# Where the running maxima of the next heads stand among the scores and values of a causal attention

## The chip, the cores and the metric

The kernel runs on one core of one Trainium2 chip. The metric is the time of one execution in device microseconds (us), and the median over runs is compared. The profiles are one execution each, taken by the hardware profiler. A change of less than 0.3% of this kernel's time can't be told from none.

## What is computed

A transformer layer with modulation: layer norm, causal attention with rotary embedding over 16 heads of 8 dimensions on 4 sequences of 1024 tokens, a residual, a second layer norm, and a mixture of 8 experts of which each token takes two. All of it is in 32-bit floating point. The part that the change touches is the attention:

```python
scores = jnp.einsum('bnqh,bnkh->bnqk', q, k) / scale
causal = jnp.tril(jnp.ones((l, l), bool))
scores = jnp.where(causal, scores, jnp.finfo(scores.dtype).min)
attn = jax.nn.softmax(scores, axis=-1)
ctx = jnp.einsum('bnqk,bnkh->bnqh', attn, v)
```

## The kernel before

Each engine has its list of instructions, written out by hand; an engine executes its list in order, and semaphores tie the lists together. First come norm, projections and rotation, then the attention, then the second norm, the router and the experts. The change lies in the attention alone.

The attention goes through 16 *units* of four heads (one sequence has four). Queries are taken in two chunks of 512 columns, keys in blocks of 128. A unit has twelve *key steps*, 0 to 11: steps 0 to 3 are chunk 0 with key blocks 0 to 3, all on the diagonal, so that 512, 384, 256 and 128 columns are left; steps 4 to 7 are chunk 1 with the full blocks 0 to 3 (512 columns each); steps 8 to 11 are chunk 1 with its diagonal blocks (512, 384, 256, 128).

A step's scores are made in pairs of matmuls that fill two of three PSUM banks. Steps with 512 or 384 columns have four single heads, so two pairs, the *first* and the *second*; the narrower ones have one pair, with two heads in a bank (`score`, L1044). ScalarE takes the exponential of each bank (`exp`, L571) into a buffer `probs` in SBUF, with room for three steps; GpSimd zeroes the upper half of diagonal blocks (L452). A pair may be written when the bank of its second half has been read, that is when the first exponential of the pair ahead has ended. Two steps behind the scores, TensorE weighs the values with the probabilities and adds the result up in a bank of its own (`weigh_values`, L1022; four heads side by side). At the end of a chunk ScalarE copies that bank (L579).

For the exponential, the row maximum of each query must be known before the unit's scores are made. While unit u is scored, TensorE therefore makes plain scores of unit u+1 a second time in the other orientation, with queries on partitions (`max_piece`, L986, and L992 for a mask on diagonal blocks), and VectorE reduces them to maxima (`reduce_piece`, L755). A unit has 20 such pieces, here *max 0* to *max 19*. Each fills a pair of banks, of which there are two, used in turn. The same two pairs also serve two other things, each twice a unit: the maxima turned to rows (`turn_neg`, L1000; VectorE copies them at L776 and a DMA adds them to the queries), and the copied sums of a chunk turned back to tokens (`turn_context`, L1007; VectorE divides them at L783 and L785). All these are *fillings*, in one order, `PLACE`, which both engines keep. The rule of the two pairs is in `bank_of`: a filling may start when the one two places ahead of it has been read.

```python
def bank_of(place):
    if place >= 2:
        pe.wait_ge(S["emptied"], place - 1)
    return B_MAX + 2 * (place % 2)
```

Which fillings stand at which place among scores and values is decided by `vector_banks`, ahead of the run: it estimates the time of each *slot* and a cost of each piece, spreads the pieces evenly over the estimated time of a unit, and gives a table `FILLS` from slot to fillings. VectorE goes through the same table. Before, a step had four slots: first pair, slot 0, values (`VALUES_SLOT`), slot 1, second pair, slot 2, slot 3.

Of the kernel before, what the change touches and what calls it, by code (L numbers as in the profile page):

```python
# [30 lines left out]
CH = 512  # L31
NCH = B * L // CH
NB = L // P
CB = CH // P
G = 4
UNITS = B * NH // G
# [5 lines left out]
BUFS = 3  # L42
# [13 lines left out]
def key_steps():  # L56

    out = []
    for c in range(2):
        for kb in range(CB * (c + 1)):  # L60
            out.append((c, kb, max(0, kb - CB * c) * P))
    return out


KEYS = key_steps()
NQ = len(KEYS)
# [3 lines left out]
def score_items():  # L70

    out, begin = [], []
    for q, (_, _, off) in enumerate(KEYS):
        begin.append(len(out))
        out += [(q, hs) for hs in (((0, 1), (2, 3)) if 2 * (CH - off) <= CH else ((0,), (2,), (1,), (3,)))]
    return out, begin + [len(out)]


ITEMS, FIRST_ITEM = score_items()
NI = len(ITEMS)  # L80
SLOTS = G * NQ
VALUES_SLOT = 1
CTX_AT = [CB * G + 2, SLOTS + 2]


def max_pieces():

    def of(qb, c0, w, part):
        banks = [((0, 1), (2, 3))] if 2 * w <= CH else [((0,), (2,)), ((1,), (3,))]
        return [(b, qb, c0, w, part) for b in banks]  # L90

    out = []
    for qb in range(CB):
        out += of(qb, 0, (qb + 1) * P, 2)
    first = len(out)
    for qb in range(CB, NB):
        out += of(qb, CH, (qb - CB + 1) * P, 1) + of(qb, 0, CH, 0)
    return out, first


PIECES, FIRST_CHUNK_PIECES = max_pieces()
NP = len(PIECES)
NEG0_AT = FIRST_CHUNK_PIECES + 3
NEG1_AT = 3
EARLY = 3 * G
PIECE, NEG, CTX = "piece", "neg", "ctx"


def vector_banks():

    step = [(CH - KEYS[(q + 2) % NQ][2]) * G for q in range(NQ)]
    time = [(step[n // G] + 200 * (FIRST_ITEM[n // G + 1] - FIRST_ITEM[n // G])) / G for n in range(SLOTS)]
    cost = [150 + 2 * w * len(banks[0]) for banks, _, _, w, _ in PIECES]
    fills, place = {}, {}

    def fill(slot, kind, unit, which):
        place[kind, unit, which] = len(place)  # L120
        fills.setdefault(slot, []).append((kind, unit, which))

    def piece(slot, v, m):
        if m == NEG0_AT:
            fill(slot, NEG, v, 0)
        if m == NEG1_AT and v:
            fill(slot, NEG, v - 1, 1)
        fill(slot, PIECE, v, m)

    for m in range(NP):  # L130
        piece(-1, 0, m)
    begins = [(v, m, v + sum(cost[:m]) / sum(cost) - sum(time[SLOTS - EARLY:]) / sum(time))
              for v in range(1, UNITS) for m in range(NP)]
    i = 0
    while begins[i][2] < 1:
        piece(-1, *begins[i][:2])
        i += 1
    for s in range(SLOTS * UNITS):
        u, n = divmod(s, SLOTS)
        now = u + 1 + sum(time[:n + 1]) / sum(time)  # L140
        while i < len(begins) and begins[i][2] < now:
            piece(s, *begins[i][:2])
            i += 1
        if s == SLOTS * (UNITS - 1) - G:
            fill(s, NEG, UNITS - 1, 1)
        for c in range(2):
            if s >= CTX_AT[c] and (s - CTX_AT[c]) % SLOTS == 0:
                fill(s, CTX, (s - CTX_AT[c]) // SLOTS, c)
    fill(SLOTS * UNITS, CTX, UNITS - 1, 1)
    assert i == len(begins) and len(place) == UNITS * (NP + 4)  # L150
    return fills, place


FILLS, PLACE = vector_banks()


def build(nc, x, w_in5, cols_in, bv, wo, wgT, w1T, w3T, w2T, cT, wmod,
# [6 lines left out]
    with ExitStack() as ctx:  # L164
# [31 lines left out]
        def region(*tenants):  # L196

            out, sizes = {}, []
            for t in tenants:
                stack = ExitStack()  # L200
                sizes.append((sum(int(np.prod(s[1:])) * (2 if d == BF16 else 4) for _, s, d in t), t))
                for name, shape, dt in t:
                    out[name] = sb(name, shape, dt, stack)
                stack.close()
            most = max(s for s, _ in sizes)
            sb(f"region_{len(regions)}", [P, most // 4])
            regions.append(most)
            return out
# [718 lines left out]
        def _(pe):  # L927
# [45 lines left out]
            def max_piece(v, m):  # L973

                banks, qb, c0, w, part = PIECES[m]
                k = v % BUFS
                if m == 0:
                    pe.wait_ge(qk_loaded[k], 16 * UNIT_DMAS * (v // BUFS + 1))
                bank = bank_of(PLACE[PIECE, v, m])
                heads, first = len(banks[0]), banks[0][0]  # L980

                def rows(n):
                    return slice(PAIR * n, PAIR * (n + 1))

                for n in range(2):
                    last = mm(ps[:, bank + n, 0:heads * w], q_s[k][rows(n), qb * P:(qb + 1) * P],  # L986
                              k_s[k][rows(n), first:first + heads, c0:c0 + w], start=True, stop=True)
                if part:
                    for part_rows, keys in enumerate((P, PAIR)):
                        for n in range(2):  # L990
                            half, dst = rows(n), ps[:, bank + n, 0:heads * w].rearrange("p (h w) -> p h w", h=heads)
                            last = mm(dst[:, :, w - keys:], identb[half, part_rows, :],  # L992
                                      maskb[half, part_rows, P - keys:].unsqueeze(1).broadcast_to([PAIR, heads, keys]),
                                      start=False, stop=True, skip_group_check=True)
                last.then_inc(S["filled"], 1)

            def turn_neg(v, c):
                bank = bank_of(PLACE[NEG, v, c])
                pe.wait_ge(S["neg_lo"], 2 * v + (c + 1))
                tp(ps[0:G * 2 * CB, bank, 0:P], neg_split[:, c].rearrange("p h s q -> p (h s q)").bitcast(F32), identf[:]  # L1000
                   ).then_inc(S["filled"], 1)

            def turn_context(u, c):
                bank = bank_of(PLACE[CTX, u, c])
                pe.wait_ge(S["ctx_evac"], 2 * u + (c + 1))
                for a in range(CB):
                    last = tp(ps[:, bank, a * P:(a + 1) * P], cat[:, c, a * P:(a + 1) * P], identf[:])  # L1007
                last.then_inc(S["filled"], 1)
# [19 lines left out]
            def score(u, q, j):  # L1028

                c, kb, off = KEYS[q]  # L1030
                k, w, n = u % BUFS, CH - off, FIRST_ITEM[q] + j
                if j % 2 or n >= FIRST_ITEM[q + 1]:
                    return
                if kb == j == 0:
                    pe.wait_ge(neg_loaded[c], 16 * NEG_DMAS * (u + 1))
                at = NI * u + n
                if at + 1 >= SCORE_RING:
                    pe.wait_ge(S["score_banks_free"], at + 2 - SCORE_RING)
                heads = len(ITEMS[n][1])
                for i in range(heads):  # L1040
                    for bank in range(2):
                        h = ITEMS[n + bank][1][i]
                        rows = slice(PAIR * (h // 2), PAIR * (h // 2 + 1))
                        last = mm(ps[:, (at + bank) % SCORE_RING, i * w:(i + 1) * w],  # L1044
                                  k_s[k][rows, h % 2, kb * P:(kb + 1) * P],
                                  q_s[k][rows, c * CH + off:(c + 1) * CH], start=True, stop=True)
                        if i == heads - 1:
                            last.then_inc(S["scores_ready"], 1)

            def fill_banks(slot):  # L1050
                for kind, u, which in FILLS.get(slot, ()):
                    if kind == PIECE:
                        max_piece(u, which)
                    elif kind == NEG:
                        turn_neg(u, which)
                    else:
                        turn_context(u, which)
# [2 lines left out]
            pe.wait_ge(S["rope_read"], 4 * B + START)  # L1060
            fill_banks(-1)
            for g in range(NQ * UNITS + 2):
                for j in range(G):
                    if g < NQ * UNITS:
                        score(*divmod(g, NQ), j)
                    if g >= 2:
                        if j == VALUES_SLOT:
                            weigh_values(*divmod(g - 2, NQ))
                        fill_banks(G * (g - 2) + j)
            fill_banks(SLOTS * UNITS)  # L1070


# [157 lines left out]
```

## Time and profile before

| | |
|---|---|
| median of 3 runs | 974.5 us (974.26 to 976.88) |
| profiled execution | 972.87 us, of it the span from first to last instruction 970.8 |
| attention, first to last exponential | 109.4 to 594.6 us |
| TensorE matmuls busy | 812.1 us, 84% |
| VectorE busy | 704.5 us, 73% |
| ScalarE busy | 531.8 us, 55% |
| GpSimd busy | 369.0 us, 38% |

The busy shares are means over the whole run; for a change in the attention the busy times of one unit there count. A start that comes close behind another says that TensorE streams; an idle time in brackets with a releaser says that it waited.

### The profile page before, as it was taken

The numbers are of one execution on the slowest core, as the hardware profiler recorded it, in microseconds if no ns is written. First come the engines' busy times: TensorE is split into PE (matmuls) and PEld (weight loads), VectorE is DVE, ScalarE is ACT, GpSimd is POOL, SyncE is SP. The second block draws the span as 40 slices with busy tenths as digits, with TensorE's granted clock in tenths as the row PEclk, the third lists the DMA queues.
The fourth block names the chain that finished last, engine by engine and source line by source line (L and its number), as shares of the span: only waits on it lengthen the run. The fifth ranks groups of instructions, "written<-read, shape, count | busy, mean of one in ns | idle before, by whom it ended". The sixth has DMA issues, their size and how long they took to land.

```text
span 970.8 us, 15704 instructions
## 1 busy us (share of the span) xinstructions
PE 812.1 (84%) x5406; PEld 471.0 (49%) x5406; DVE 704.5 (73%) x1136; ACT 531.8 (55%) x1002; POOL 369.0 (38%) x382
## 2 busy tenths in 40 slices
PE   4767788889888898888988887665799999999997
PEld 3433333333333333333333333444578778778775
DVE  4868688788887878788878731786577777777776
ACT  3221267666776667666667675242355555555553
POOL 3674111122111221112111122743566666667664
PEclk9987599999999999999999999775799999999999
DMA  6486401111011110111001000000512222222210
GB/s 202 145 248 195 151 16 36 36 36 36 2 36 36 37 29 8 36 37 36 22 16 37 3 2 1 1 0 5 127 55 79 65 69 66 70 65 65 72 36 11
DMA packets 33257, 54.03 MB, mean 56 GB/s; under 512 B 4784, under 2 KB 14640, under 8 KB 32688
## 3 DMA queue, kind: packets, MB, share of 16 engines
q1 hardware_dynamic: 31312, 50.48, 18.4%
q10 hardware_dynamic: 1888, 2.80, 0.9%
q8 instruction: 35, 0.57, 0.2%
q14 instruction: 22, 0.18, 0.1%
HBM read 37.40 MB, written 15.34 MB: 54 GB/s over the span
## 4 chain that ended last, share of the span: by engine, by line
PE 41%; POOL 18%; issue 14%; DVE 14%; ACT 8%; DMA 2%; SPq 2%; ACTq 1%; POOLq 0%; DVEq 0%
POOL gw_f L513 16%; PE ps L1022 14%; PE ps L1044 11%; DVE neg L755 9%; PE ps L986 8%; ACT probs L571 6%; PE ps L992 2%; PE ps L1007 1%; DMA k_split<-qk_lo 1%; SPq L328 1%; DVE xn L291 1%; PE ps L957 1%; ACT k L534 1%; DMA beforej<-in_before 1%; PE ps L1102 1%
## 5 line engine op out<-in xcount | busy, mean ns | idle before, releaser
L755 DVE TENSOR_REDUCE neg<-ps 128x2 f32<-128x1024 f32 (+2 forms) x320 | 351.5, 1117 | 97.5 <-PE ps L992 60.3
L571 ACT ACTIVATE probs<-ps 128x512 f32<-128x512 f32 (+2 forms) x640 | 320.4, 555 | 178.5 <-PE ps L1044 172.1
L452 POOL TENSOR_SCALAR_AFFINE_SELECT probs<-probs 128x512 f32<-128x512 f32 x128 | 81.2, 634 | 422.7 <-ACT probs L571 422.7
L513 POOL TENSOR_TENSOR gw_f<-g_f,wb 128x512 f32<-128x512 f32 x128 | 187.5, 1480 | 105.5 <-DVE g_f L887 92.3
L1044 PE MATMUL ps<-q,k 64*128 64x512 f32 (+3 forms) x768 | 150.4, 416 | 44.6 <-ACT probs L571 44.2
L986 PE MATMUL ps<-k,q 64*128 64x512 f32 (+2 forms) x640 | 145.5, 451 | 29.6 <-DVE neg L755 27.0
L1022 PE MATMUL ps<-probs,v_unit 128*32 128x512 f32 (+3 forms) x1536 | 168.0, 510 | 0.4 <-POOL probs L452 0.2
L892 DVE TENSOR_TENSOR g_lo<-gw_f,g_hi 128x512 fp32r<-128x512 f32 x128 | 117.1, 915 | 57.4 <-ACT g_hi L638 57.0
L1044 PEld LDWEIGHTS ps<-q,k 64*128 64x128 f32 x768 | 69.0, 190 | 127.7 <-ACT probs L571 120.6
L638 ACT ACTIVATE g_hi<-gw_f 128x512 fp32r<-128x512 f32 x128 | 80.9, 632 | 77.5 <-POOL gw_f L513 70.7
L986 PEld LDWEIGHTS ps<-k,q 64*128 64x128 f32 x640 | 63.0, 193 | 110.5 <-DVE neg L755 55.8
L634 ACT ACTIVATE s_f<-ps 128x512 f32<-128x512 f32 x128 | 75.8, 592 | 62.8 <-PE ps L1135 62.8
L887 DVE TENSOR_TENSOR g_f<-ps,s_f 128x512 f32<-128x512 f32 x128 | 87.5, 684 | 24.5 <-ACT s_f L634 23.1
L1133 PE MATMUL ps<-h_hi,w_hi 128*128 (+1 forms) x256 | 101.7, 397 | 1.7 <-DVE g_f L887 1.2
L1134 PE MATMUL ps<-h_lo,w_hi 128*128 (+1 forms) x256 | 101.3, 396 | 0.0
L1135 PE MATMUL ps<-h_hi,w_lo 128*128 (+1 forms) x256 | 101.1, 395 | 0.0
L1144 PE MATMUL ps<-g_hi,w_hi 128*128 128x512 f32 x128 | 51.6, 403 | 8.2 <-DVE g_lo L892 8.1
L992 PE MATMUL ps<-maskb,identb 64*128 64x128 bf16 (+2 forms) x768 | 57.2, 229 | 0.0
L1133 PEld LDWEIGHTS ps<-h_hi,w_hi 128*128 128x128 f32 x256 | 49.0, 191 | 12.4 <-DVE g_f L887 1.4
L1135 PEld LDWEIGHTS ps<-h_hi,w_lo 128*128 128x128 f32 x256 | 49.1, 192 | 10.5
L1134 PEld LDWEIGHTS ps<-h_lo,w_hi 128*128 128x128 f32 x256 | 49.1, 192 | 10.3
L1146 PE MATMUL ps<-g_hi,w_lo 128*128 128x512 f32 x128 | 50.4, 394 | 0.0
(109 smaller groups left out, 738.7 us busy)
## 6 DMA issues: line engine op xcount, KB each, us to landing
wb<-expert_w SPq DMA_DIRECT2D x64, 256.0 KB, 3.2
q<-q_split SPq DMA_DIRECT2D x64, 104.0 KB
k<-k_split SPq DMA_DIRECT2D x64, 96.0 KB
q_split<-qk_hi SPq DMA_DIRECT2D x16, 256.0 KB, 3.2
k_split<-qk_hi SPq DMA_DIRECT2D x16, 256.0 KB, 3.4
x_sb<-in_x SPq DMA_DIRECT2D x4, 512.0 KB, 4.9
q_split<-qk_lo SPq DMA_DIRECT2D x8, 256.0 KB, 3.4
k_split<-qk_lo SPq DMA_DIRECT2D x8, 256.0 KB, 3.5
```

The lines of the kernel that those rows point to most:

```text
L452: nc.gpsimd.affine_select(out=tile, in_=tile, compare_op=ALU.is_ge, fill=0.0, base=0, pattern=[[0, G], [1, P]], channel_multiplier=-1).the ...
L513: nc.gpsimd.tensor_tensor(gw_f[:, f % AHEAD, :], g_f[:, f % AHEAD, :], wb[:, f // 2, :], ALU.mult).then_inc(S["gw_done"], 1)
L571: nc.scalar.activation(probs[:, q % BUFS, heads[0]:heads[-1] + 1, off:], ps[:, at % SCORE_RING, 0:len(heads) * (CH - off)].rearrange("p (h ...
L755: nc.vector.tensor_reduce(dst, src, axis=X, op=ALU.max, negate=True).then_inc(S["emptied"], 1)
L887: nc.vector.tensor_tensor(g_f[:, f % AHEAD, :], ps[:, 2 * (f % 2) + 1, :], s_f[:, f % AHEAD, :], ALU.mult).then_inc(S["g_done"], 1)
L892: nc.vector.tensor_tensor(g_lo[:, f % AHEAD, :], gw_f[:, f % AHEAD, :], g_hi[:, f % AHEAD, :].bitcast(F32), ALU.subtract).then_inc(S["glo_ ...
L986: last = mm(ps[:, bank + n, 0:heads * w], q_s[k][rows(n), qb * P:(qb + 1) * P], k_s[k][rows(n), first:first + heads, c0:c0 + w], start=Tru ...
L1022: last = mm(ps[32 * h:32 * h + 32, B_CTX, off:], v_unit[:, u % BUFS, kb, h, :], probs[:, q % BUFS, h, off:], start=kb == 0, stop=kb == CB ...
L1044: last = mm(ps[:, (at + bank) % SCORE_RING, i * w:(i + 1) * w], k_s[k][rows, h % 2, kb * P:(kb + 1) * P], q_s[k][rows, c * CH + off:(c + 1 ...
L1133: mm(bank, hi[:, fs], h2_hi[:, tok], start=True, stop=False)
L1134: mm(bank, hi[:, fs], h2_lo[:, tok], start=False, stop=False)
L1135: last = mm(bank, lo[:, fs], h2_hi[:, tok], start=False, stop=True)
```

## The change

Each step now has two slots in place of four. The order in a step is: first pair, values, slot 0, second pair, slot 1; and `SHARE` gives slot 1 the whole estimated time of the step, so that all maxima fall into slot 1, behind the second pair (behind the values where a step has no second pair). The place of the context turn is slot 1 of the same steps. The estimate of a step's time and the costs are new, and the turned maxima (`NEG`) are counted in them as work of 350 of its units. What is computed, the number of instructions, the number of bank pairs and the order of the fillings up to two swaps are as before.

```diff
-SLOTS = G * NQ
-VALUES_SLOT = 1
-CTX_AT = [CB * G + 2, SLOTS + 2]
+HALVES = 2
+SLOTS = HALVES * NQ
+CTX_AT = [HALVES * CB + 1, SLOTS + 1]
...
+SHARE = (0.0, 1.0)
...
-    step = [(CH - KEYS[(q + 2) % NQ][2]) * G for q in range(NQ)]
-    time = [(step[n // G] + 200 * (FIRST_ITEM[n // G + 1] - FIRST_ITEM[n // G])) / G for n in range(SLOTS)]
-    cost = [150 + 2 * w * len(banks[0]) for banks, _, _, w, _ in PIECES]
...
+    time = [step_time(n // HALVES) * SHARE[n % HALVES] for n in range(SLOTS)]
...
             def score(u, q, j):
 
                 c, kb, off = KEYS[q]
-                k, w, n = u % BUFS, CH - off, FIRST_ITEM[q] + j
-                if j % 2 or n >= FIRST_ITEM[q + 1]:
+                k, w, n = u % BUFS, CH - off, FIRST_ITEM[q] + 2 * j
+                if n >= FIRST_ITEM[q + 1]:
                     return
...
             for g in range(NQ * UNITS + 2):
-                for j in range(G):
+                for half in range(HALVES):
                     if g < NQ * UNITS:
-                        score(*divmod(g, NQ), j)
+                        score(*divmod(g, NQ), half)
                     if g >= 2:
-                        if j == VALUES_SLOT:
+                        if half == 0:
                             weigh_values(*divmod(g - 2, NQ))
-                        fill_banks(G * (g - 2) + j)
+                        fill_banks(HALVES * (g - 2) + half)
```

The two tables give for a unit in the middle of the attention this place to each filling, named by the step whose scores are made there (the values are those of two steps before):

| step | before: behind first pair, behind values, behind second pair | after: behind second pair (or values) |
|---|---|---|
| 0 | -, max 2, turned maxima and max 3 | max 2, turned maxima, max 3 |
| 1 | -, max 4, - | max 4 |
| 2 | max 5, context and max 6, - | max 5, max 6, context |
| 3 | -, max 7, - | max 7, max 8 |
| 4 | -, max 8, turned maxima and max 9 | turned maxima, max 9 |
| 5 | -, -, max 10 | max 10, max 11 |
| 6 | max 11, -, max 12 and context | max 12, max 13, context |
| 7 | max 13, max 14, max 15 | max 14, max 15 |
| 8 | -, max 16, max 17 | max 16 |
| 9 | -, -, max 18 | max 17, max 18 |
| 10 | max 19, -, - | max 19 |
| 11 | max 0, max 1, - | max 0, max 1 |

The instruction lists of TensorE show it as follows. `ps<-q,k` is a score pair (x4 with two heads in a bank), `ps<-probs,v_unit` the values, `ps<-k,q` a maximum with its masks `ps<-maskb,identb`, `ps<-identf,cat` a context turn. The lines of the changed kernel are 16 higher (L1060 is L1044 of before).

TensorE in step 2, before, from its score pair to that of step 3:

```order
L1044 MATMUL ps<-q,k 128x256 x4
L986 MATMUL ps<-k,q 128x512 x2
L992 MATMUL ps<-maskb,identb 128x128 x2
L992 MATMUL ps<-maskb,identb 128x64 x2
L1022 MATMUL ps<-probs,v_unit 32x512 x4
L1007 MATMUL ps<-identf,cat 128x128 x4
L986 MATMUL ps<-k,q 128x256 x2
L992 MATMUL ps<-maskb,identb 128x256 x2
L992 MATMUL ps<-maskb,identb 128x2x64 x2
L1044 MATMUL ps<-q,k 128x128 x4
```

The same place in the changed kernel:

```order
L1060 MATMUL ps<-q,k 128x256 x4
L1038 MATMUL ps<-probs,v_unit 32x512 x4
L1002 MATMUL ps<-k,q 128x512 x2
L1008 MATMUL ps<-maskb,identb 128x128 x2
L1008 MATMUL ps<-maskb,identb 128x64 x2
L1002 MATMUL ps<-k,q 128x256 x2
L1008 MATMUL ps<-maskb,identb 128x256 x2
L1008 MATMUL ps<-maskb,identb 128x2x64 x2
L1023 MATMUL ps<-identf,cat 128x128 x4
L1060 MATMUL ps<-q,k 128x128 x4
```

The context turn has gone from its place ahead of max 6 to the end, behind max 5 and max 6, and no values stand between the three.

TensorE in step 6, before, from its first pair to that of step 7:

```order
L1044 MATMUL ps<-q,k 128x512 x2
L986 MATMUL ps<-k,q 128x512 x2
L1022 MATMUL ps<-probs,v_unit 32x512 x4
L1044 MATMUL ps<-q,k 128x512 x2
L986 MATMUL ps<-k,q 128x384 x2
L992 MATMUL ps<-maskb,identb 128x128 x2
L992 MATMUL ps<-maskb,identb 128x64 x2
L1007 MATMUL ps<-identf,cat 128x128 x4
L1044 MATMUL ps<-q,k 128x512 x2
```

The same place in the changed kernel:

```order
L1060 MATMUL ps<-q,k 128x512 x2
L1038 MATMUL ps<-probs,v_unit 32x512 x4
L1060 MATMUL ps<-q,k 128x512 x2
L1002 MATMUL ps<-k,q 128x384 x2
L1008 MATMUL ps<-maskb,identb 128x128 x2
L1008 MATMUL ps<-maskb,identb 128x64 x2
L1002 MATMUL ps<-k,q 128x384 x2
L1008 MATMUL ps<-maskb,identb 128x128 x2
L1008 MATMUL ps<-maskb,identb 128x64 x2
L1023 MATMUL ps<-identf,cat 128x128 x4
L1060 MATMUL ps<-q,k 128x512 x2
```

Max 11, which was behind the first pair, has gone to step 5, and max 13 has come in from step 7, between max 12 and the context turn.

TensorE in step 8, before, from its first pair to that of step 9:

```order
L1044 MATMUL ps<-q,k 128x512 x2
L1022 MATMUL ps<-probs,v_unit 32x512 x4
L986 MATMUL ps<-k,q 128x512 x2
L992 MATMUL ps<-maskb,identb 128x128 x2
L992 MATMUL ps<-maskb,identb 128x64 x2
L1044 MATMUL ps<-q,k 128x512 x2
L986 MATMUL ps<-k,q 128x512 x2
L992 MATMUL ps<-maskb,identb 128x128 x2
L992 MATMUL ps<-maskb,identb 128x64 x2
L1044 MATMUL ps<-q,k 128x384 x2
```

The same place in the changed kernel:

```order
L1060 MATMUL ps<-q,k 128x512 x2
L1038 MATMUL ps<-probs,v_unit 32x512 x4
L1060 MATMUL ps<-q,k 128x512 x2
L1002 MATMUL ps<-k,q 128x512 x2
L1008 MATMUL ps<-maskb,identb 128x128 x2
L1008 MATMUL ps<-maskb,identb 128x64 x2
L1060 MATMUL ps<-q,k 128x384 x2
```

Max 16 has gone from ahead of the second pair to behind it, and max 17 to step 9.

## Rows read from the trace of the kernel before

**Rows 1.** Two units: window, its length, busy times (instructions), granted clock, DMA share, GB/s.

```profile
341.70:371.98 30.28, 26.33 (x244) 11.34 (x244) 24.34 (x32) 20.78 (x43) 5.42 (x9) 1.00 0.12 29
...
371.98:403.68 31.70, 27.75 (x244) 11.66 (x244) 24.38 (x32) 20.78 (x43) 5.42 (x9) 0.95 0.11 28
```

**Rows 2.** Groups by line: instructions, busy and mean ns, idle before and releasers.

```profile
L1044 PE MATMUL ps<-q,k 64*128 64x512 f32 (+3 forms) x768 | 150.4, 416 | 44.6 <-ACT probs L571 44.2
...
L1007 PE MATMUL ps<-identf,cat 128*128 128x128 f32 x128 | 21.4, 291 | 0.8 <-ACT cat L579 0.8
```

**Rows 3.** TensorE in time: start, length, instruction (L1044 scores, L986 maxima), idle before.

```profile
341.70 0.50 PE L1044 MATMUL ps<-q,k 64*128 64x512 f32 x2
...
345.14 0.49 PE L1044 MATMUL ps<-q,k 64*128 64x512 f32 x2 [0.45 <-ACT probs L571]
...
346.56 0.50 PE L986 MATMUL ps<-k,q 64*128 64x512 f32 x2
...
347.00 0.47 PE L1044 MATMUL ps<-q,k 64*128 64x512 f32 x2
...
348.16 0.45 PE L1044 MATMUL ps<-q,k 64*128 64x384 f32 x2 [0.34 <-ACT probs L571]
...
354.20 0.47 PE L1044 MATMUL ps<-q,k 64*128 64x512 f32 x2
...
356.77 0.44 PE L986 MATMUL ps<-k,q 64*128 64x384 f32 x2 [0.53 <-DVE neg L755]
...
357.15 0.42 PE L1044 MATMUL ps<-q,k 64*128 64x384 f32 x2
...
359.30 0.50 PE L1044 MATMUL ps<-q,k 64*128 64x256 f32 x4 [0.58 <-ACT probs L571]
359.63 0.40 PE L986 MATMUL ps<-k,q 64*128 64x512 f32 x2
...
361.06 0.66 PE L1007 MATMUL ps<-identf,cat 128*128 128x128 f32 x4
...
361.65 0.39 PE L986 MATMUL ps<-k,q 64*128 64x256 f32 x2
...
362.02 0.42 PE L1044 MATMUL ps<-q,k 64*128 64x128 f32 x4
...
363.15 0.50 PE L986 MATMUL ps<-k,q 64*128 64x512 f32 x2
...
366.20 0.50 PE L986 MATMUL ps<-k,q 64*128 64x512 f32 x2 [0.88 <-DVE neg L755]
...
369.03 0.50 PE L1044 MATMUL ps<-q,k 64*128 64x512 f32 x2 [0.45 <-ACT probs L571]
...
371.02 0.34 PE L986 MATMUL ps<-k,q 64*128 64x384 f32 x2
...
371.98 0.50 PE L1044 MATMUL ps<-q,k 64*128 64x512 f32 x2
```

**Rows 4.** TensorE in the last unit, which has no maxima; L1022 are the values.

```profile
584.83 0.50 PE L1044 MATMUL ps<-q,k 64*128 64x512 f32 x2
585.25 1.06 PE L1022 MATMUL ps<-probs,v_unit 128*32 128x512 f32 x8
586.25 0.51 PE L1044 MATMUL ps<-q,k 64*128 64x512 f32 x2
587.44 0.50 PE L1044 MATMUL ps<-q,k 64*128 64x512 f32 x2 [0.68 <-ACT probs L571]
```

**Rows 5.** VectorE's reduces in the unit of rows 3; x2 are two in succession.

```profile
347.20 2.36 DVE L755 TENSOR_REDUCE neg<-ps 128x2 f32<-128x1024 f32 x2 [0.58 <-PE ps L992]
...
360.17 1.23 DVE L755 TENSOR_REDUCE neg<-ps 128x2 f32<-128x1024 f32 x1 [0.44 <-PE ps L992]
...
363.70 2.45 DVE L755 TENSOR_REDUCE neg<-ps 128x2 f32<-128x1024 f32 x2 [0.57 <-PE ps L986]
...
371.51 0.96 DVE L755 TENSOR_REDUCE neg<-ps 128x2 f32<-128x768 f32 x1 [0.47 <-PE ps L992]
```

More of the change, by code:

```diff
@@ L104, with columns, step_time @@
 NEG1_AT = 3
-EARLY = 3 * G
+EARLY = 3 * HALVES
 PIECE, NEG, CTX = "piece", "neg", "ctx"
+SHARE = (0.0, 1.0)
 def vector_banks():
-    step = [(CH - KEYS[(q + 2) % NQ][2]) * G for q in range(NQ)]
-    time = [(step[n // G] + 200 * (FIRST_ITEM[n // G + 1] - FIRST_ITEM[n // G])) / G for n in range(SLOTS)]
-    cost = [150 + 2 * w * len(banks[0]) for banks, _, _, w, _ in PIECES]
+    def columns(q):
+        return CH - KEYS[q % NQ][2]
+    def step_time(q):
+        s, v = columns(q + 2), columns(q)
+        exps = 0.84 * G * s + 170 * len(range(FIRST_ITEM[(q + 2) % NQ], FIRST_ITEM[(q + 2) % NQ + 1]))
+        scores, values = (0.57 * s + 370 if s > CH // 2 else 400), 1.66 * v + 145
+        return max(exps, 1.45 * (scores + values))
+    time = [step_time(n // HALVES) * SHARE[n % HALVES] for n in range(SLOTS)]
+    events = []
+    for m, (banks, _, _, w, _) in enumerate(PIECES):
+        if m == NEG1_AT:
+            events.append((NEG, 1, 350))
+        if m == NEG0_AT:
+            events.append((NEG, 0, 350))
+        events.append((PIECE, m, 150 + 2 * w * len(banks[0])))
+    cost = [t for _, _, t in events]
     fills, place = {}, {}
@@ L121, in fill, with event @@
         fills.setdefault(slot, []).append((kind, unit, which))
[L123 to L133, printed above, removed]
+    def event(slot, v, kind, which):
+        before = int((kind, which) == (NEG, 1))
+        if v >= before:
+            fill(slot, kind, v - before, which)
+    for kind, which, _ in events:
+        event(-1, 0, kind, which)
+    begins = [(v + sum(cost[:m]) / sum(cost) - sum(time[SLOTS - EARLY:]) / sum(time), v, kind, which)
+              for v in range(1, UNITS) for m, (kind, which, _) in enumerate(events)]
     i = 0
-    while begins[i][2] < 1:
-        piece(-1, *begins[i][:2])
+    while begins[i][0] < 1:
+        event(-1, *begins[i][1:])
         i += 1
@@ L140, in vector_banks @@
         now = u + 1 + sum(time[:n + 1]) / sum(time)
-        while i < len(begins) and begins[i][2] < now:
-            piece(s, *begins[i][:2])
+        while i < len(begins) and begins[i][0] < now:
+            event(s, *begins[i][1:])
             i += 1
-        if s == SLOTS * (UNITS - 1) - G:
+        if s == SLOTS * (UNITS - 1) - HALVES:
             fill(s, NEG, UNITS - 1, 1)
```

## Prediction

> **What bounds the kernel now.** I read the page's groups first, then one unit of the attention stage on TensorE and VectorE in order of time, then the unit that has no maxima left. Between 128.5 and 556.5 us fourteen units follow each other, each with the same twelve key steps; eleven of them like the one from 341.70, in 30.28 us at a granted clock of 1.00, and three like the one from 371.98, in about 31.7 at 0.95 [rows 1]. In a unit of 30.28 us TensorE is busy 26.33, VectorE 24.34, ScalarE 20.78: none is full. What sets the time is TensorE's fixed order, in which everything behind a waiting instruction waits too. It waits for two things: scores for the exponential that frees their bank (44.2 us over the run [rows 2]), and fillings of the two bank pairs for the reduce that empties them, as 0.53 us at 356.77 and 0.88 us at 366.20 [rows 3]. A third filling needs the first one read, since there are two pairs of banks.
>
> Steps are measured below from the first score pair of one step to that of the next. From [rows 3], in the unit from 341.70 to 371.98: step 7 takes 3.44 us (341.70 to 345.14), step 8 3.02 (to 348.16), steps 9 to 11 together 6.04 (to 354.20), step 0 of the next unit 2.95 (to 357.15), step 1 2.15 (to 359.30), step 2 2.72 (to 362.02), steps 3 to 5 7.01 (to 369.03), step 6 2.95 (to 371.98). They add up to 30.28.
>
> **What the change gains: steps 7 and 8.** In step 8 the second score pair stands behind the weighing and maximum 16: the first pair starts at 345.14, maximum 16 at 346.56, the second pair at 347.00, 1.86 us after the first, and the next step 1.16 us later [rows 3]. Step 7 has max 13, the weighing and max 14 there. In the new order only the weighing stands between the pairs. The last unit, which has no maxima, runs exactly that order: pair at 584.83, weighing 585.25, second pair 586.25, next step 587.44 [rows 4]. So such a step takes 2.61 us, of which 1.19 is the chain from a pair through its first exponential to the pair that takes its bank. The fillings that now follow the second pair, two of 0.33 (359.30 to 359.63 is a comparable issue [rows 3]), fit under that 1.19 where their banks are free. Steps 7 and 8: from 6.46 to 5.22, **-1.24 us** a unit.
>
> **What it costs: three fillings in a row.** Three steps now issue three fillings with nothing between, and the third must wait until the first has been reduced. Before, a weighing of about 1.0 us or a score pair lay between them.
> - Step 2: max 5, max 6, context. The weighing starts 0.42 after the pair and takes 1.00 [rows 4]; max 5 then needs 0.64 from its issue to its reduce (346.56 on TensorE [rows 3], 347.20 on VectorE [rows 5], also behind a weighing), 1.23 of reduce (360.17 [rows 5]) and 0.05 back (the reduces from 363.70 last 2.45, to 366.15 [rows 5]; the filling starts at 366.20 [rows 3]); the context turn 0.59 (361.06 to 361.65 [rows 3]). Sum 3.93 for 2.72: **+1.21**. The wait itself is 1.92 less the issue of max 5 (0.44, as 346.56 to 347.00) and max 6 (0.37, as 361.65 to 362.02 [rows 3]): 1.11.
> - Step 6: max 12, max 13, context. 0.42 + 1.00 for the weighing, 0.33 for the second pair, 0.49 to the reduce of 384 columns (371.02 [rows 3] to 371.51 [rows 5]), 0.96 of it, 0.05 back, 0.59 context: 3.84 for 2.95, **+0.89**. The wait is 1.50 less two issues of about 0.4: 0.70.
> - Step 0: max 2, maxima turned, max 3. The second pair cannot start before 1.19 after the first (bank); 0.33, then 0.49 + 0.96 + 0.05 until max 2 is emptied, 0.38 for max 3 (356.77 to 357.15 [rows 3]): 3.40 for 2.95, **+0.45**. The wait is again 1.50 less two issues of about 0.4: 0.70, where 0.53 was before.
> Behind each wait stand the next step's scores, so ScalarE runs dry and the time is exposed whole.
>
> **The other steps.** Steps 3 to 5: max 7 is issued at 363.15 behind the weighing, as it will be after, and its and max 8's reduces end 3.0 us later (363.70 + 2.45 [rows 5]); max 9 waits for that at 366.20 [rows 3]. Issuing max 8 earlier doesn't end it sooner: **0**. Steps 9 to 11: max 17, 18 and 19 are reduced in a row and max 1 waits for the third. From the pair of step 9: 0.42 + 1.00 + 0.33, 0.54 to the reduce (359.63 [rows 3] to 360.17 [rows 5]), three reduces of 1.22 (half of 2.45 [rows 5]), 0.05, 0.44 for max 1: 6.44 for 6.04, **+0.40**; if the exponentials of narrower steps let the weighing start 0.1 sooner, +0.3. I take 0.3. Step 1 is two chains through exponentials before and after: 0. VectorE, ScalarE and GpSimd do the same work as before, and no DMA moves past another: SyncE and GpSimd execute the same list.
>
> **Sum.** -1.24 + 1.21 + 0.89 + 0.45 + 0.30 = +1.61 us a unit, 31.9 for 30.28. Fourteen units of this kind: the first lacks the context filling in step 2 (about -1), the fifteenth runs only the steps up to 10 with maxima (about +1), so 14 x 1.61 = 22.5. The last unit has no maxima and the same order: 0. The profiled execution took 972.87; 972.9 + 22.5 = 995.4. The median of the runs is 974.5, 1.6 above it: **997 us**.
>
> **Bounds.** No row shows three fillings with nothing between them. The nearest are the two waits with one pair or one turn between, 0.53 and 0.88. If each of the three waits is only 0.53, they are 1.59 in place of 1.11 + 0.70 + 0.70 = 2.51, the unit loses 0.69, and the median is 974.5 + 9.7 = 984. If each is 1.11 (3.33 together), the unit loses 2.43: 1009. I take the worked-out ones, since their parts are all measured.
>
> **Rivals.** (a) *Faster.* The steps with three fillings cost nothing: VectorE empties the first while TensorE issues the second, as would be if its reduce started with the first matmul and there were slack behind it. Then the gain of steps 7 and 8 stays without the 2.51, and without the 0.3 of steps 9 to 11: 1.61 - 2.51 - 0.30 = -1.20 a unit, 14 x 1.20 = 17 less, 958. For it speaks that TensorE's work would fit (26.33 us). The point that decides is where the three waits come to 2.51 - 1.61 = 0.90 together, 0.30 each; the smallest such wait now is 0.53, and it has work in between. 9%.
> (b) *No change.* The waits come to about 0.90, because the maxima further back have been read by then and exponentials would have held the scores anyway: within 972 to 977. 8%. Within 0.3% (2.9 us) is about what a measurement of this kernel can't tell from no change.
> (c) *The clock falls in every unit.* Now three units of fourteen run at a mean granted clock of 0.95 and take 31.70 where 30.28 is usual, 1.42 us more [rows 1]: part of the unit at 1.2 GHz, the rest at 2.4. The 0.88 wait at 366.20 [rows 3] lies in a unit at 1.00, so such a wait alone does not bring the fall. With longer waits in three steps it could fall in all: eleven more falls of 1.42 are 15.6 us, 1013 in all. 15%. It may as well fall nowhere, 4 us less; both lie in the range.
> The Trainium skill (TensorE: Matmul & The Clock Gate, section "A second HAM failure mode: psum-queue depth-cycling") has such a case: a kernel that goes round its PSUM banks pauses TensorE briefly and often between groups of matmuls, and the clock swings between its two levels. By that rule the time would be (c)'s; the trace so far bears it out in three units of fourteen.
>
> **Chances and range.** My forecast, slower, 984 to 1009, has 68%; (c) 15%, (b) 8%, (a) 9%. The range 983 to 1013 takes in the forecast with its bounds and (c), and leaves out (a) and (b), 17%, and little else. Faster by over 0.3%: 0.09; within: 0.08; slower: 0.83.
>
> **What would show it.** In the changed kernel's trace: steps 7 and 8 at 2.6 us each; the context turns, which wait 0.8 us over the whole run now [rows 2], waiting for VectorE some 1.1 and 0.7 us, 14 to 15 times each, about 26 us; step 0 at 3.4 with max 3 waiting 0.7; unit 31.9. TensorE busy per unit about unchanged. I am wrong if the context turns wait under 10 us in all, if steps 7 and 8 still take 3 us (then some wait of the second pair was not the filling ahead of it), or if more than a few units show 0.95 in the clock.

## The result and the profile after

Four executions of the changed kernel took 1000.74, 989.53, 1003.08 and 1005.99 us, median 1001.9, and those of before on the same chip 975.7. The ratio is 1.023 with a 95% interval of 1.0176 to 1.0284: 2.3% slower. The ratio leaves the longest run of the changed kernel out. The profile belongs to the run of 1000.74 (span 998.6).

The executions of the changed kernel differ more than those of before do, so the profile is read in two parts: the unit at full clock, and how many units are not at full clock. First TensorE's groups of the changed kernel (scores L1060, maxima L1002, context turns L1023; columns as in [rows 2]):

```profile
L1060 PE MATMUL ps<-q,k 64*128 64x512 f32 (+3 forms) x768 | 155.6, 430 | 33.5 <-ACT probs L587 30.0
L1002 PE MATMUL ps<-k,q 64*128 64x512 f32 (+2 forms) x640 | 135.6, 451 | 27.9 <-DVE neg L771 26.2 <-issue 1.5
...
L1023 PE MATMUL ps<-identf,cat 128*128 128x128 f32 x128 | 21.9, 296 | 24.0 <-DVE neg L771 23.2 <-ACT cat L595 0.8
```

The scores wait 30.0 us for exponentials, where they waited 44.2. The context turns wait 23.2 us for VectorE's reduces, where they had waited 0.8 in all, for ScalarE [rows 2]. Gain and cost show in two lines.

Three units of the changed kernel, from step 0 to step 0 (columns as in [rows 1]):

```profile
270.01:302.88 32.87, 28.14 (x248) 11.91 (x244) 23.71 (x32) 20.78 (x42) 5.42 (x9) 0.95 0.11 27
302.88:334.73 31.85, 26.81 (x250) 11.53 (x244) 23.72 (x32) 20.77 (x42) 5.42 (x9) 1.00 0.12 28
334.73:367.89 33.16, 28.20 (x248) 11.86 (x244) 23.71 (x32) 20.88 (x42) 5.42 (x9) 0.95 0.11 26
```

At a granted clock of 1.00 a unit takes 31.85 us, where it took 30.28 [rows 1]; TensorE, VectorE and ScalarE are about as busy as before. Units at 0.95 take 32.9 to 33.2. In this profile eight of fourteen units (counted from step 7 to step 7, from 128.5 us on) are longer than 31.9 us, one of them, around 480 us, by 3.0; before there were three.

TensorE in the unit at full clock, its steps and the three fillings in a row; these rows answer to [rows 3] and [rows 4]:

```profile
302.88 0.47 PE L1060 MATMUL ps<-q,k 64*128 64x512 f32 x2
...
305.88 0.44 PE L1002 MATMUL ps<-k,q 64*128 64x384 f32 x2 [0.81 <-DVE neg L771]
...
306.25 0.42 PE L1060 MATMUL ps<-q,k 64*128 64x384 f32 x2
...
308.26 0.50 PE L1060 MATMUL ps<-q,k 64*128 64x256 f32 x4 [0.25 <-ACT probs L587]
308.85 1.07 PE L1038 MATMUL ps<-probs,v_unit 128*32 128x512 f32 x8
309.84 0.50 PE L1002 MATMUL ps<-k,q 64*128 64x512 f32 x2
...
310.28 0.36 PE L1002 MATMUL ps<-k,q 64*128 64x256 f32 x2
...
311.77 0.66 PE L1023 MATMUL ps<-identf,cat 128*128 128x128 f32 x4 [0.94 <-DVE neg L771]
312.36 0.44 PE L1060 MATMUL ps<-q,k 64*128 64x128 f32 x4
...
319.29 0.49 PE L1060 MATMUL ps<-q,k 64*128 64x512 f32 x2 [0.23 <-ACT probs L587]
...
320.87 0.50 PE L1060 MATMUL ps<-q,k 64*128 64x512 f32 x2
321.20 0.34 PE L1002 MATMUL ps<-k,q 64*128 64x384 f32 x2
...
321.48 0.42 PE L1002 MATMUL ps<-k,q 64*128 64x384 f32 x2
...
322.70 0.66 PE L1023 MATMUL ps<-identf,cat 128*128 128x128 f32 x4 [0.70 <-DVE neg L771]
323.28 0.50 PE L1060 MATMUL ps<-q,k 64*128 64x512 f32 x2
...
325.89 0.50 PE L1060 MATMUL ps<-q,k 64*128 64x512 f32 x2 [0.22 <-ACT probs L587]
...
328.50 0.44 PE L1060 MATMUL ps<-q,k 64*128 64x384 f32 x2 [0.35 <-ACT probs L587]
...
334.73 0.48 PE L1060 MATMUL ps<-q,k 64*128 64x512 f32 x2
```

VectorE in the same unit, with the reduces that two of the context turns wait for (answers to [rows 5]):

```profile
310.49 1.23 DVE L771 TENSOR_REDUCE neg<-ps 128x2 f32<-128x1024 f32 x1 [1.20 <-PE ps L1008]
...
321.68 1.82 DVE L771 TENSOR_REDUCE neg<-ps 128x2 f32<-128x768 f32 x2 [0.45 <-PE ps L1008]
```

Step 2 runs from 308.26 to 312.36. Max 5 is issued at 309.84 and max 6 at 310.28; the reduce of max 5 runs from 310.49 to 311.72, and the context turn starts at 311.77 after 0.94 us of idle time. Step 6 (319.29 to 323.28) has the same with max 12 at 321.20: max 13 follows at 321.48, the first of the two reduces that start at 321.68 takes about 0.91, and the turn goes at 322.70 after 0.70. In step 0 (302.88 to 306.25) max 3 waits 0.81 at 305.88. Steps 7 and 8, from 323.28 over 325.89 to 328.50, take 2.61 each, as in the last unit of before [rows 4].

Step by step, from the starts of the first pairs in a unit at full clock (us):

| step | before | predicted | after |
|---|---|---|---|
| 0 | 2.95 | 3.40 | 3.37 |
| 1 | 2.15 | 2.15 | 2.01 |
| 2 | 2.72 | 3.93 | 4.10 |
| 3 to 5 | 7.01 | 7.01 | 6.93 |
| 6 | 2.95 | 3.84 | 3.99 |
| 7 and 8 | 6.46 | 5.22 | 5.22 |
| 9 to 11 | 6.04 | 6.34 | 6.23 |
| unit | 30.28 | 31.89 | 31.85 |

### The profile page after: what moved, and what is told of

Same layout as the page of the kernel before. It is cut to its first block, busy times and chain, and to the rows that moved or that the text cites. A ratio compares the mean times of both kernels' runs of the same rounds, so it can differ in the third digit from the quotient of the medians.

```text
span 998.6 us, 15704 instructions
## 1 busy us (share of the span) xinstructions
PE 830.2 (83%) x5406; PEld 478.7 (48%) x5406; DVE 695.0 (70%) x1136; ACT 532.3 (53%) x1002; POOL 369.1 (37%) x382
## 4 chain that ended last, share of the span: by engine, by line
PE 41%; POOL 17%; issue 15%; DVE 14%; ACT 8%; DMA 2%; SPq 2%; ACTq 1%; POOLq 0%; DVEq 0%
POOL gw_f L529 16%; PE ps L1038 13%; PE ps L1060 13%; DVE neg L771 9%; PE ps L1002 7%; ACT probs L587 7%; PE ps L1023 2%; PE ps L1008 2%; PE ps L1118 1%; DMA k_split<-qk_lo 1%; SPq L344 1%; PE ps L1110 1%; PE ps L973 1%; DMA beforej<-in_before 1%; ACT g_hi L654 1%
## 5 line engine op out<-in xcount | busy, mean ns | idle before, releaser
L771 DVE TENSOR_REDUCE neg<-ps 128x2 f32<-128x1024 f32 (+2 forms) x320 | 346.4, 1114 | 136.7 <-PE ps L1008 91.0
L1060 PE MATMUL ps<-q,k 64*128 64x512 f32 (+3 forms) x768 | 155.6, 430 | 33.5 <-ACT probs L587 30.0
L1038 PE MATMUL ps<-probs,v_unit 128*32 128x512 f32 (+3 forms) x1536 | 172.2, 522 | 2.1 <-POOL probs L468 0.2
L1002 PE MATMUL ps<-k,q 64*128 64x512 f32 (+2 forms) x640 | 135.6, 451 | 27.9 <-DVE neg L771 26.2
L1060 PEld LDWEIGHTS ps<-q,k 64*128 64x128 f32 x768 | 70.8, 192 | 146.4 <-ACT probs L587 138.3
L1002 PEld LDWEIGHTS ps<-k,q 64*128 64x128 f32 x640 | 63.3, 198 | 95.3 <-DVE neg L771 60.7
L1038 PEld LDWEIGHTS ps<-probs,v_unit 128*32 128x32 f32 x1536 | 31.5, 109 | 42.7 <-issue 26.1
```

The source lines that it names most:

```text
L771: nc.vector.tensor_reduce(dst, src, axis=X, op=ALU.max, negate=True).then_inc(S["emptied"], 1)
L1038: last = mm(ps[32 * h:32 * h + 32, B_CTX, off:], v_unit[:, u % BUFS, kb, h, :], probs[:, q % BUFS, h, off:], start=kb == 0, stop=kb == CB ...
```

## The experiments

Theory: the wait for the reduce of the first of three fillings in a row is the loss, and the second pair freed of fillings ahead of it is the gain. Rivals: the loss is TensorE's clock; or TensorE loses the time on issuing. "Unit" below is the usual length of a unit at full clock. A *fall* is a unit that is longer than that by over 0.5 us; the falls are counted in the one execution of each kernel that was profiled.

| kernel | median us | ratio to before (95%) | unit us | falls in fourteen units of the profile |
|---|---|---|---|---|
| before | 973.96 to 975.92 | | 30.28 | 3 |
| changed | 1001.91 | 1.023 (1.018 to 1.028) | 31.85 | 8 |
| context ahead | 986.03 (974.04 to 996.68) | no interval | 30.37 | 3 |
| short reduces | 974.48 | 1.000 (0.998 to 1.002) | 30.51 | 2 |
| one three in a row | 997.80 | 1.024 (1.020 to 1.027) | 31.66 | 6 |
| pairs only | 966.30 | 0.991 (0.988 to 0.995) | 29.80 | 2 |
| matmuls repeated | 991.69 | 1.016 (1.011 to 1.020) | 31.85 | 0 |
| max 19 behind values | 960.51 | 0.985 (0.980 to 0.989) | 29.39 | 2 |
| turned maxima early | 943.63 | 0.966 (0.960 to 0.971) | 28.10 | 0 |
| max 5 early | 934.86 | 0.958 (0.954 to 0.963) | 27.90 | 0 |

**The context turn ahead of the second pair.**

```diff
-CTX_AT = [HALVES * CB + 1, SLOTS + 1]
+CTX_AT = [HALVES * CB, SLOTS]
```

> The changed kernel with one thing moved: the context turn stands directly behind the values, ahead of the second score pair, so that no step has max, max, context in a row. Theory (the third filling waits for the reduce of the first): the waits of 0.94 and 0.70 us ahead of the context turns go. Step 6 then is 0.58 + 1.00 + 0.59 + 1.19 = 3.36 us for 4.00. Step 2 falls from 4.09 to about 3.0, but max 9 in step 4 still waits for the reduces of max 5 to 8, which start only about 0.5 earlier, so steps 2 to 4 together gain about 0.45. Unit 30.75 for 31.85, 14 units 15 us less, about 985 us for 1000, with the clock as in the changed kernel. Rival 1 (the loss is the clock falling more often, 1.2 in place of 2.4 GHz for some us): the time falls only as far as the falls become fewer, at most some 5 us, and the unit at full clock stays at 31.85. Rival 2 (TensorE loses the time on issuing, not waiting): no change.

TensorE of this kernel in steps 2 to 6:

```profile
269.44 0.66 PE L1023 MATMUL ps<-identf,cat 128*128 128x128 f32 x4
270.02 0.50 PE L1002 MATMUL ps<-k,q 64*128 64x512 f32 x2
...
272.97 0.50 PE L1002 MATMUL ps<-k,q 64*128 64x512 f32 x2 [0.20 <-DVE neg L771]
...
279.65 0.66 PE L1023 MATMUL ps<-identf,cat 128*128 128x128 f32 x4
```

The context turns at 269.44 and 279.65 have no idle time before them. Step 6 takes 3.34 us (expected 3.36), steps 2 to 4 gain 0.8 together, not 0.45, although a wait of 0.20 appears at max 8 (272.97). The unit is 30.37, back where it was before. Rivals 1 and 2 wanted 31.85. The times spread over 974 to 997 us: granted clocks of 0.936 and 0.936 go with 974 and 977, and 0.917 and 0.914 with 995 and 997. So the same program loses 20 us in some executions and not in others, at an unchanged order; the profile is that of 974, and where the others lose it is not on record. The median of 986 lies between the two groups, and that it agrees with the expected 985 is chance. The unit is what decides here, and it came out lower than expected (30.75).

**Shorter reduces for the first of three.**

```diff
+                w = w // 2 if v and m in (2, 5, 12) else w
                 dst = neg[:, part, banks[0][0]::G // 2 if n == 1 else 1, qb % CB].rearrange("p (b j) -> p b j", j=n)
                 src = ps[:, bank_of(at):bank_of(at) + 2, 0:n * w].rearrange("p b (j w) -> p b j w", j=n)
```

> The changed kernel, in which the reduces of max 2, 5 and 12 read only the first half of their columns (the rest of these maxima is left out). They are the first of the three fillings in a row. Theory: the third filling waits for that reduce, so the wait shrinks by what the reduce gets shorter: max 5 from 1.23 to about 0.69, max 2 and 12 from 0.96 to about 0.55. 0.54 + 0.41 + 0.41 = 1.36 us a unit, 19 us in all: 981 for 1000. Rivals (the clock, or issuing): the unit at full clock stays at 31.85 and the time within 5 us.

VectorE's reduce of max 5 in this kernel:

```profile
269.52 0.69 DVE L772 TENSOR_REDUCE neg<-ps 128x2 f32<-128x512 f32 x1 [1.20 <-PE ps L1009]
```

TensorE's context turns of steps 2 and 6 in the same unit (L1024):

```profile
270.27 0.65 PE L1024 MATMUL ps<-identf,cat 128*128 128x128 f32 x4 [0.41 <-DVE neg L772]
...
280.80 0.66 PE L1024 MATMUL ps<-identf,cat 128*128 128x128 f32 x4 [0.31 <-DVE neg L772]
```

The kernel leaves the second half of these columns out. The reduce of max 5 lasts 0.69 for 1.23; the wait ahead of the context turn falls by the same, from 0.94 to 0.41, and the other from 0.70 to 0.31. Steps 0, 2 and 6 take 2.97, 3.55 and 3.60, 1.34 less together (1.36 expected). This is the most direct evidence: nothing but the length of three reduces was changed, and TensorE got it back whole. The median is 7 us below the expected 981; the profile has six falls fewer than that of the changed kernel, which at some 1.4 us each is about that.

**One three in a row, in the old order.** From here on the table of the kernel before is kept and single fillings are moved by a list of their slots (four to a step as before; slot 0 is the first of step 2, `3 * G + 3` the last of step 5). The order of fillings follows the slots. The function that sorts the fillings anew by this list is not shown.

```diff
+MOVED = {(PIECE, 5): 1, (PIECE, 6): 3, (CTX, 1): 3}
```

> The kernel before, with the fillings of step 2 alone put in the changed order: values, max 5, max 6, context in a row, where before max 5 stood ahead of the values and the context between values and max 6. Theory: step 2 grows from 2.72 to 4.09 us as in the changed kernel, and nothing gives it back, since max 9 in step 4 waits for reduces that start later as well: 1.3 us a unit, 14 units 18 us, 993 us for 975. Rival (steps 3 to 5 give it back, since they wait for VectorE anyway): 975 to 980.

Step 2 of this kernel on TensorE, from its pair to that of step 3:

```profile
310.09 0.50 PE L1060 MATMUL ps<-q,k 64*128 64x256 f32 x4 [0.58 <-ACT probs L587]
...
313.60 0.66 PE L1023 MATMUL ps<-identf,cat 128*128 128x128 f32 x4 [0.94 <-DVE neg L771]
314.18 0.44 PE L1060 MATMUL ps<-q,k 64*128 64x128 f32 x4
```

Two units of this kernel, the second with a fall (columns as in [rows 1]):

```profile
305.00:336.66 31.66, 26.69 (x249) 11.37 (x244) 24.12 (x31) 20.78 (x42) 5.43 (x9) 1.00 0.11 28
336.66:369.81 33.15, 28.18 (x250) 11.74 (x244) 24.16 (x31) 20.79 (x42) 5.43 (x9) 0.95 0.11 27
```

Step 2 takes 4.09 us and the turn waits 0.94, exactly as in the changed kernel, and the other steps stay as before to 0.03: nothing is given back. 1.38 a unit are 19 us; the other 4 or so are falls, six for three. They come in every second unit and in step 6 (4.3 to 4.5 us for 2.95), where before they came in every third, also in step 6. Steps 3 to 6 are the same in both kernels but for the fall. So whether a fall comes depends on more than the work around it. The added wait of 0.94 is in step 2, and the falls still come in step 6, whose own order is as before; and in the next kernel, whose step 2 is ordered as before, both falls lie in step 2 (4.3 us for 2.72).

**The gaining part alone.**

```diff
+MOVED = {(PIECE, 11): 3 * G + 3, (PIECE, 13): 5 * G + 3, (PIECE, 14): 5 * G + 3, (PIECE, 15): 6 * G + 3,
+         (PIECE, 16): 6 * G + 3, (PIECE, 17): 7 * G + 2}
```

> The kernel before, with the gaining part alone: no filling ahead of the second pair in steps 6 to 8 and none ahead of their values. Max 11 goes behind the second pair of step 5, max 13 and 14 behind that of step 7, max 15 and 16 of step 8, max 17 to step 9 with 18. No three in a row; the order of all fillings is as before. Theory: steps 7 and 8 take 2.61 us each for 3.44 and 3.02, step 6 about 2.8 for 2.95, steps 9 to 11 about 6.2 for 6.04: 1.2 us a unit less, 17 us, 958 for 975. Rival (VectorE gets its work too late, and what steps 7 and 8 gain is waited out by max 1 and max 3 behind): unit at 30 or above, 970 to 976.

TensorE from step 8 to step 11:

```profile
313.36 0.49 PE L1061 MATMUL ps<-q,k 64*128 64x512 f32 x2
...
315.97 0.44 PE L1061 MATMUL ps<-q,k 64*128 64x384 f32 x2
...
318.36 0.50 PE L1061 MATMUL ps<-q,k 64*128 64x256 f32 x4
319.43 0.50 PE L1003 MATMUL ps<-k,q 64*128 64x512 f32 x2 [0.57 <-DVE neg L772]
...
320.86 0.44 PE L1061 MATMUL ps<-q,k 64*128 64x128 f32 x4
```

Step 8 takes 2.61 (313.36 to 315.97), step 7 as much, step 6 2.87: as expected. But step 10 takes 2.50 for 1.66 (318.36 to 320.86), since max 19, ahead of the values there, waits 0.57 for the reduce of max 17, which had come a step later. The rival was right for 0.85 us of the gain, though the wait stands at max 19 and not at max 1 or 3: 0.9% faster, not 1.7%, between the times of theory and rival.

**The pauses filled.** The matmuls of max 6 are issued four times, of max 13 three times, each turned maximum three times.

```diff
+EXTRA = {6: 3, 13: 2}
...
-                for n in range(2):
+                for n in list(range(2)) * (1 + EXTRA.get(m, 0) * (v > 0)):
                     last = mm(ps[:, bank + n, 0:heads * w], q_s[k][rows(n), qb * P:(qb + 1) * P],
...
+                for _ in range(3):
+                    last = tp(ps[0:G * 2 * CB, bank, 0:P], neg_split[:, c].rearrange("p h s q -> p (h s q)").bitcast(F32), identf[:])
+                last.then_inc(S["filled"], 1)
```

> The changed kernel, in which TensorE repeats work of the fillings that stand ahead of a wait: the two matmuls of max 6 four times, those of max 13 three times, each turned maximum three times. Same results, some 1.9 us more of issue on TensorE a unit. Theory (there TensorE only waits for VectorE): the repeats lie inside the waits of 0.94, 0.70, 0.82 and 0.59 us; steps 0, 2, 4 and 6 keep 3.37, 4.09, 2.87 and 4.00 us to within 0.1, the unit at full clock stays at 31.85 to 32.0. Rival (TensorE's issue sets the time): 1.9 us a unit, 26 us, 1027. It also asks whether the falls of the clock come from these pauses: if so there are fewer than the eight units of the changed kernel's profile, and the time is up to 8 us less; if the falls come anyway, as many.

TensorE in steps 2 and 6 of this kernel (L1062 scores, L1003 maxima, L1025 context turns):

```profile
306.80 0.50 PE L1062 MATMUL ps<-q,k 64*128 64x256 f32 x4 [0.24 <-ACT probs L588]
...
308.81 0.72 PE L1003 MATMUL ps<-k,q 64*128 64x256 f32 x8
...
310.30 0.66 PE L1025 MATMUL ps<-identf,cat 128*128 128x128 f32 x4 [0.58 <-DVE neg L772]
310.89 0.44 PE L1062 MATMUL ps<-q,k 64*128 64x128 f32 x4
...
320.02 0.77 PE L1003 MATMUL ps<-k,q 64*128 64x384 f32 x6
...
321.24 0.66 PE L1025 MATMUL ps<-identf,cat 128*128 128x128 f32 x4 [0.36 <-DVE neg L772]
```

Two of its units (columns as in [rows 1]):

```profile
301.39:333.25 31.86, 27.98 (x263) 12.38 (x258) 23.72 (x32) 20.77 (x42) 5.42 (x9) 1.00 0.11 28
333.25:365.11 31.86, 27.98 (x264) 12.39 (x258) 23.72 (x32) 20.78 (x42) 5.42 (x9) 1.00 0.12 28
```

The repeats lie in the waits: max 6 has eight matmuls and the idle time ahead of the turn is 0.58 for 0.94; max 13 has six and it is 0.36 for 0.70. The turn still comes 3.50 us after the step's start (306.80 to 310.30), 3.51 without the repeats, and the unit is 31.84 to 31.87 in all fourteen cases: TensorE's issue is not what bounds there. The repeats added 1.17 us of busy time a unit (27.98 for 26.81), not 1.9, so the rival's price is 16 us and not 26; none of it showed. And no unit shows a fall; this kernel, with more work, takes 1% less than the changed one by the medians: 991.69 for 1001.91, in executions of 991.55 to 992.26 that agree to 0.1%. Its span of 989.5 is 9.1 less than that of the changed kernel's profile. But the shortest execution of the changed kernel, 989.53 us at a granted clock of 0.941, did as well without repeats.

**Towards a better order.** Three more kernels followed from the table of steps, each built on the one before. Max 19 behind the values of step 10:

```diff
+         (PIECE, 19): 8 * G + 1}
```

> The kernel with the gaining part alone, and max 19 moved in step 10 from ahead of the values to behind them. There it waited for the reduce of max 17, and step 10 took 2.51 us for 1.66. Theory: step 10 takes 1.77 as in the changed kernel, step 11 2.06, unit 29.13 for 29.80, 9 us less: 957. Rival (the wait is only handed on to max 1 in step 11): unit 29.8, 966.

Step 10 takes 1.76, but step 11 rises to 2.31 and not 2.06: 0.25 us more than expected is handed on to max 1. The unit is 29.39 for the expected 29.13. Then the turned maxima, the shortest to be read, stand first of three, and behind the values:

```diff
+         (PIECE, 19): 8 * G + 1, (NEG, 1): 10 * G + 1, (PIECE, 2): 10 * G + 3, (NEG, 0): 2 * G + 1, (PIECE, 8): 2 * G + 3}
```

> As the kernel with max 19 behind the values, and the turned maxima put behind the values in steps 0 and 4, ahead of the second pair, with both maxima behind it: turned, max 2, max 3 and turned, max 8, max 9. Then the third filling waits for the short copy of 0.27 us and not for a reduce. Theory: step 0 falls from 2.96 to 2.45 (1.26 to the second pair, 1.19 to the next step), step 4 from 3.21 to 2.46; VectorE then gets max 8 and 9 about as late as before, so some is lost behind: unit 28.2, 13 us less than with max 19 alone, about 945. Rival (VectorE is the limit by then, 24.3 us busy a unit and the gaps between its reduces): the waits move to steps 2 and 6 and the unit stays above 28.8.

Steps 0 and 4 take 2.40 and 2.29 (expected 2.45 and 2.46), steps 1 and 5 some 0.15 more than before this move, and the unit 28.10, as expected. Two things were changed at once, so which of them removes the wait is not shown: the first of the three fillings is now one that VectorE copies in 0.27 us, and a score pair stands between it and the two maxima. Last, max 5 in the last slot of step 1:

```diff
+         (PIECE, 19): 8 * G + 1, (NEG, 1): 10 * G + 1, (PIECE, 2): 10 * G + 3, (NEG, 0): 2 * G + 1, (PIECE, 8): 2 * G + 3, (PIECE, 5): -1}
```

> As with the turned maxima early, and max 5 moved from step 2 to behind the second pair of step 1, where the chain through the exponential leaves room. Theory: step 2 falls from 2.72 to about 2.45, step 1 rises by 0.1 at most, 0.2 us a unit less: 942. Rival (max 5 waits for max 3's reduce there and holds the scores of step 2): 945 to 950, no gain.

One unit of this kernel:

```profile
305.87:333.77 27.90, 26.68 (x248) 11.72 (x244) 23.80 (x32) 20.78 (x42) 5.44 (x9) 1.00 0.14 32
```

Step 2 falls from 2.73 to 2.54, step 1 stays. The unit gains 0.2 as expected, 3 us in all; the median fell by 9, of which the rest lies outside these units: in the profiles the stretch of some 35 us that holds the last unit, which has no maxima, ran at a clock of 0.74 in the kernel ahead and 0.90 in this. At 934.86 us this order is 4.2% faster than before. TensorE is busy 26.68 of 27.90 us.

## Why the prediction came out as it did

**Steps 7 and 8**, -1.24 us forecast: -1.24. The last unit of before had shown the step without fillings, and it was the right row.

**Three in a row**, steps 2, 6 and 0, +1.21, +0.89 and +0.45 forecast: +1.38, +1.04 and +0.42. The mechanism is shown twice: shortening the reduce shortens the wait by as much, and one such triple put alone into the old order costs 1.37. The two terms with a context were 0.17 and 0.15 too small. The 0.42 us from the pair to the values came from a step that waits for nothing else; in steps 2 and 6 the values open a chunk, and by the code they wait for ScalarE's copy of the old sums, so that they begin 0.59 after the pair (308.26 to 308.85). ScalarE's copies in this unit end 0.15 ahead of the values of step 2 (308.85) and of step 6 (319.87):

```profile
308.11 0.59 ACT L595 ACTIVATE cat<-ps 128x512 f32<-128x512 f32 x1
...
319.13 0.59 ACT L595 ACTIVATE cat<-ps 128x512 f32<-128x512 f32 x1
```

What an instruction waits for besides was in the code, and I took the price from a row in which that wait was absent. The last unit of before has it in its step 6, 0.58 from the pair to the values:

```profile
582.07 0.50 PE L1044 MATMUL ps<-q,k 64*128 64x512 f32 x2 [0.68 <-ACT probs L571]
582.65 1.07 PE L1022 MATMUL ps<-probs,v_unit 128*32 128x512 f32 x8
```

That the copy is the cause is read from the code and these rows; no run tried it apart. The waits themselves were put at 1.11, 0.70 and 0.70 and measured 0.94, 0.70 and 0.81.

**Steps 9 to 11**, +0.30 forecast: +0.19. The chain was as read: in the changed kernel the reduces of max 17, 18 and 19 run in a row from 330.69 for 3.49 us, and max 1 starts at 334.24, 0.06 behind them. But the sum had given +0.40, lowered to +0.30 by a guess, and its price for three reduces, 3.66, came from a row of 2.45 for two, where 2.36 stood beside it [rows 5]. **Step 1**, 0 forecast: -0.14, as max 4 no longer stands ahead of its second pair; the forecast took this step of before for two chains through exponentials, and [rows 3] show such a wait at its end alone (0.58 at 359.30). **Steps 3 to 5**, 0 forecast: -0.08. These make up for the 0.15s by luck, and the unit of 31.85 agrees with 31.89 closer than its terms do.

**The clock** was the step that missed most. The sum left the falls as they were, three; there were eight in the profile, and more than a few was a sign of being wrong by the prediction's own words. I had given falls in all units 15%, and what came lies between. From the units: eight falls cost 11.4 us over 31.85, the three of before 4.2, so 7 of the 27.8 us by which the profiled spans differ; the units at full clock make about 22, as the sum said (22.5), and what is left, 1.4 us the other way, lies outside these units. The four executions of the changed kernel lie between 989.5 and 1006, so the forecast of 997 for a median of 1001.9 owes something to which of them came; the unit at full clock is what tests the terms.

With the pauses filled by repeated matmuls the profile shows no fall where it had eight. The rule of the Trainium skill that was cited (TensorE: Matmul & The Clock Gate, section "A second HAM failure mode: psum-queue depth-cycling") agrees with that in direction. That the falls are due to these pauses is not shown. The changed kernel had one execution at 0.941 without repeats, and the repeats' profile shows 0.940. TensorE's idle time a unit, its length less the busy time, is 3.9 us with the repeats and no fall (31.86 less 27.98), and 3.0 with max 19 behind the values and two falls (29.39 less 26.35). What decides which unit gets one stays open too: the same wait stands in every unit.

**The rivals.** Faster and no change needed three waits of 0.90 together; they were 2.45. That VectorE gives the time back in steps 3 to 5 was tried apart and did not happen. That the unit at full clock loses time on TensorE's issue and not on a wait is excluded by the repeats, which cost nothing.

## What to carry to other kernels

With a ring of two buffers, count how many uses stand in a row without other work between them: from the third on the producer waits for the consumer's whole latency (here 1.93 us from the issue of max 5 to the context turn), and an engine that executes in order passes that wait on to all behind. Put what is consumed fastest first (tried here together with a score pair behind it), and let long independent work (here the values) stand between two uses, but not ahead of an instruction that another engine is waiting for. And price a moved instruction from a row in which it has the same waits.

## What was not expected of the hardware

A unit at full clock repeats to 0.05 us in a profile, but the mean granted clock of a whole run differs between executions of one program: the changed kernel took 989.53 us at 0.941 and 1003.08 at 0.926, the one with the context ahead 974 at 0.936 and 997 at 0.914. That these are more or fewer falls in the attention is not shown, since one execution of each kernel was profiled. The falls cost 1.0 to 1.6 us each, once 3.0. The two kernels in which TensorE idles least (1.7 and 1.2 us in units of 28.10 and 27.90) showed none in fourteen units, but neither did the one with repeats, which idles 3.9.
